# Loops written out and unread bfloat16 products on TensorE in the middle stage of a two-layer decoder kernel

### Which function is being tuned?

```python
x = x + lorentz_attention(ln(x))                    # 16 heads of 8, spike mask
x = x + cross_and_self_mha_lstm_ffn(ln(x), ctx)     # two attentions, LSTM over 64 steps, dense 128-512-128
x = x + moe_top1(ln(x))                             # 8 experts 128-256-128, one chosen, gelu
x = x + ttt_fast_weights(ln(x))                     # 16 heads of 64, chunks of 64 tokens, W and b updated per chunk
x = x + attention_layer(ln(x), ctx)                 # causal self attention, cross attention, dense 128-512-128
x = x + moe_top2(ln(x))                             # 8 experts 128-256-128, two chosen, relu
```

### Which lines change?

The four `Fori` loops become Python loops: the stages are written out into the program, one after the other, with constants where registers stood. And PE gets, in every middle stage, 34 products of 128 x 512 in bfloat16 whose result nobody reads: 3 after the last expert, 13 after the turn back, 3 after the turn of the normed tiles, all into bank 0, and 15 after the end of `fast_tensor`, into bank 7. No semaphore is added: the products stand between PE's own instructions, and nothing waits for them but what stands behind them on PE and the meeting of the engines at the stage's end.

```diff
--- before.py
+++ after.py
@@ -1239,7 +1239,7 @@
         S = Signals(nc, sems)
         first_stage(S, 0, None, None)
         first_stage(S, 1, 0, None)
-        with nc.Fori(0, GROUPS - 2) as g:
+        for g in range(GROUPS - 2):
             first_stage(S, g + 2, g + 1, g)
         first_stage(S, None, GROUPS - 1, GROUPS - 2)
         first_stage(S, None, None, GROUPS - 1)
@@ -1494,7 +1494,7 @@
             S = Signals(nc, sems)
             project_first(S)
             lstm_steps(S, 0, True, False)
-            with nc.Fori(1, SEQ // LSTM_UNROLL - 1) as i:
+            for i in range(1, SEQ // LSTM_UNROLL - 1):
                 lstm_steps(S, i * LSTM_UNROLL, False, False)
             lstm_steps(S, SEQ - LSTM_UNROLL, False, True)
             feed_last(S)
@@ -1822,6 +1822,11 @@
             mm = nc.tensor.matmul(bank(4)[0:PART_ROWS, t * P:(t + 1) * P], cw_parts[:, t, :, :], w["ident_bf16"][:, :],
                                   start=True, stop=True)
         mm.then_inc(S[f"{tag}_cw_turned"], 1)
+
+    def idle_products_tensor(b, count):
+
+        for n in range(count):
+            nc.tensor.matmul(bank(b), w["sel"][:, 0, :], w["fw_b_rows"][:, 0:512], start=True, stop=True)
 
     def expert_biases_tensor(pe, S, tag):
         pe.wait_ge(S[f"{tag}_cwT"], 2)
@@ -2311,10 +2316,14 @@
                         expert_in_tensor(pe, S, "moe0", e)
                     if e >= ahead:
                         expert_out_tensor(pe, S, "moe0", e - ahead)
+                idle_products_tensor(0, 3)
                 back_tensor(pe, S, "moe0", plans["moe0"].yT, 5)
+                idle_products_tensor(0, 13)
 
                 transpose_tiles(pe, S, "ln_unit", lambda t: GT * LN_TURN["ln4"] + t + 1, x_norm, bank(7), "ln4_turned")
+                idle_products_tensor(0, 3)
                 fast_tensor(pe, S, following is not None)
+                idle_products_tensor(7, 15)
 
             @block.scalar
             def _(act):
@@ -2379,7 +2388,7 @@
             def _(pool):
                 nc.gpsimd.tensor_copy(h_cur[:, :].rearrange("c (b s) -> c b s", s=SEQ), dense_T[:, 0:GB, :]).then_inc(S["h_cur"], 1)
         finish_phase(nc, S)
-        with nc.Fori(0, GROUPS - 1) as g:
+        for g in range(GROUPS - 1):
             middle_stage(S, g, g + 1)
         middle_stage(S, GROUPS - 1, None)
 
```

### Where does the old version spend its time?

One profiled execution on the slowest core, in us unless ns is written; L12 is line 12 of the kernel. 1 busy time (PEld: TensorE's weight loads), 2 busy tenths in 40 slices (PEclk: granted clock), 3 DMA queues, 4 the chain that ended last, 5 costly groups with the idle time before them and its releaser, 6 DMA issues. The chain is left out here.

```text
span 2763.6 us, 39791 instructions
## 1 busy us (share of the span) xinstructions
PE 2099.4 (76%) x15161; PEld 1297.9 (47%) x15161; DVE 1638.0 (59%) x3401; ACT 1116.2 (40%) x1915; POOL 675.8 (24%) x424
## 2 busy tenths in 40 slices
PE   2587877778789858687777778686868747878887
PEld 1465655655568734434344444444443424444443
DVE  3688778787435454646363645545464547766763
ACT  2476666677444423232323323232223223344432
POOL 1466554566200011203030302122120300000000
PEclk9777788876799969888888988898988868988999
DMA  2000000000050000000000000000000000000000
GB/s 65 5 4 6 6 6 4 5 3 7 1 140 1 1 1 1 2 0 1 1 1 1 1 1 1 1 0 1 0 0 0 1 8 4 8 15 8 8 4 8
DMA packets 40468, 22.77 MB, mean 8 GB/s; under 512 B 17648, under 2 KB 36896, under 8 KB 40352
## 3 DMA queue, kind: packets, MB, share of 16 engines
q1 hardware_dynamic: 40352, 21.10, 2.9%
HBM read 18.99 MB, written 2.10 MB: 8 GB/s over the span
## 5 line engine op out<-in xcount | busy, mean ns | idle before, releaser
L2292 POOL TENSOR_TENSOR arena<-arena,fw_g 128x1024 f32<-128x1024 f32 x32 | 75.4, 2356 | 655.1 <-DVE arena L2268 655.1
L1876 DVE TENSOR_TENSOR arena<-arena,lower_banks 128x512 f32<-128x512 f32 x96 | 66.1, 688 | 145.1 <-ACT arena L1864 140.7
L2444 DVE TENSOR_TENSOR arena<-arena,lower_banks 128x512 f32<-128x512 f32 x128 | 86.8, 683 | 96.1 <-ACT arena L2435 96.1
L2112 PE MATMUL upper_banks<-arena,fw_A 64*64 64x64 f32 x2048 | 86.8, 256 | 73.8 <-DVE arena L2259 73.8
L426 ACT ACTIVATE arena<-upper_banks 128x512 f32<-128x512 f32 x192 | 107.5, 593 | 84.1 <-PE upper_banks L397 53.3
L2435 ACT ACTIVATE arena<-lower_banks,moe_b 128x512 f32<-128x512 f32 x128 | 87.9, 687 | 122.6 <-PE lower_banks L2425 120.8
L539 POOL TENSOR_TENSOR score_mha<-score_mha,row_max_mha 128x1024 f32<-128x1024 f32 x64 | 121.5, 1904 | 55.8 <-DVE row_max_mha L477 55.8
L397 PE MATMUL upper_banks<-ident,score_mha 128*128 128x128 f32 x512 | 107.5, 356 | 29.5 <-ACT score_mha L523 15.0
L2425 PE MATMUL lower_banks<-c_xT,moe_w 128*128 128x512 f32 x256 | 129.4, 620 | 0.0
L2112 PEld LDWEIGHTS upper_banks<-arena,fw_A 64*64 64x64 f32 x2048 | 82.1, 168 | 95.2 <-issue 95.2
L2451 PE MATMUL upper_banks<-arena,moe_w 128*128 128x512 f32 x256 | 123.9, 598 | 3.7 <-DVE arena L2444 3.7
(11 more groups left out here) (447 smaller groups left out, 5441.5 us busy)
## 6 DMA issues: line engine op xcount, KB each, us to landing
ctx_cur<-in_ctx_dram SPq DMA_DIRECT2D x16, 256.0 KB, 2.9
moe_w<-in_L_ffn_W_dram SPq DMA_DIRECT2D x2, 1024.0 KB
out_dram<-arena SPq DMA_DIRECT2D x8, 256.0 KB, 2.3
arena<-in_mask_Bx1x1xS_ff_dram SPq DMA_DIRECT2D x16, 64.0 KB, 2.7
arena<-in_L_xattn_lstm_w_dram SPq DMA_DIRECT2D x1, 512.0 KB, 4.6
hid_w<-in_L_xattn_ffn_w_dram SPq DMA_DIRECT2D x2, 256.0 KB, 3.0
hid_w<-in_L_xattn_w_dram SPq DMA_DIRECT2D x2, 256.0 KB
fw_q<-in_L_attn_wq_dram SPq DMA_DIRECT2D x1, 512.0 KB
```

The costliest lines, as they stand in the source:

```text
L2112: mm = nc.tensor.matmul(pair[3][rows, h * TD:(h + 1) * TD], SA[rows, h, :], grad[rows, h * TD:(h + 1) * TD], start=False, stop=(b == 1 and ...
L2444: nc.vector.tensor_tensor(hid, hid, bank(ROW_BANK), ALU.mult).then_inc(S["moe1_scaled"], 1)
```

### How long did it take before?

| what | value |
|---|---|
| median of 3 runs | 2762.8 us |
| the profiled execution's own time | 2765.26 us |
| its span, first to last instruction | 2763.6 us |
| mean granted TensorE clock (share of 2.4 GHz) | 0.844 |
| PE busy | 2099.4 us, 76% |
| DVE busy | 1638.0 us, 59% |
| ACT busy | 1116.2 us, 40% |
| POOL busy | 675.8 us, 24% |

### Did it help?

The kernel now needs 1.8% less time.

The changed kernel takes 2714.86 us (median of 4 runs, 2713.86 to 2719.71), the kernel before beside it 2764.22 (2760.71 to 2768.31). The ratio is 0.9824, 95% interval 0.9806 to 0.9843: faster by 1.8%. The forecast was 2705 us (2684 to 2731), and faster with a chance of 0.95.

What follows compares the result with a forecast made beforehand. No engine near full; time lost in handing over, at PE's slow middle-loop branch and half-clock stretches. -25.5 + 4.6 - 10.5 - 18.2 - 8.5 = -58.1 us, from the median 2762.8 to 2705 us, range 2684 to 2731.

Steps and rivals of the forecast that it cites:

- products in the LayerNorm, eight stages: Products beside the LayerNorm keep PE's clock full from L2042 to ACT's square: 3.19 us a stage, -25.5 us.
- the 15 products' cost: At middle stages' ends, products finish 0.4 us after DVE in seven stages, 1.8 in the last: +4.6 us.
- what they buy at the next start: The 15 products leave PE warmer at the next stage's start: 1.5 us for each of seven stages, -10.5 us.
- stall and loop ends, middle phase: Writing out the middle loop removes the slow-branch stall, 18.2 us, and loop-end losses of 0.43 us a branch.
- loop ends elsewhere: First phase, LSTM and second phase: 0.43 us saved per backward branch, exits at 0.3 us.
- clock phase: Stage starts move the half-clock stretches in the chunk steps: 1.7 us each, not sized, 10 us allowed.
- Turns two to six had a slow branch, the seventh did not: Middle loop: the seventh turn's 146.85 us taken as a turn without the stall, so 18.2 us falls away.
- still a pause of over 3 us with only L1822 in it: Between the 15 products and L1828: half clock may follow, so 1.7 of the 3.1 us a stage stays lost.
- The clock falling at L2042 all the same: Rival: behind the LayerNorm's turning the clock still falls, the -25.5 is lost, 2730 us; chance 0.14.
- The stall that stays: Rival: the 3.4 us belong to a middle stage's end, not the branch; 18.2 us stays, 2723 us; chance 0.07.
- PE waiting for its code: Rival: written-out loops need some 37 packets fetched, each stopping PE 3.2 us: +118, 2823 us; chance 0.04.
- second to seventh middle stage at about 142 us: Sign that the forecast is right: these stages fall from 146.85 us to about 142, the last to about 139.

Runs made afterwards that it cites:

- direct pair: The changed kernel without the 15 products at each middle stage's end, set beside the change: 2716.28 us against 2714.86.
- head: Changed kernel with 5 products between the turn of the weights and the experts' bias product, and 12 instead of 15 at the stage's end: 2709.96 us.
- all pauses: Loops written out; 62 products in the chunks, 5 at the middle stage's start, transposes in the LayerNorm, 12 products at the stage's end: 2684.27 us, ratio 0.9746 to the kernel before.
- run of transposes: Changed kernel with 6, 26 and 6 float32 transposes replacing the 3, 13 and 3 products in LayerNorm's pauses: 2715.37 us, ratio 0.9836 to the kernel before.

### Why was the prediction right, and where not?

The forecast's -58.1 us stands against -51.3 between the two profiled executions.

| step | forecast | measured |
|---|---|---|
| products in the LayerNorm, eight stages | -25.5 | -24.2 (8 x 3.03) |
| the 15 products' cost | +4.6 | +5.0 |
| what they buy at the next start | -10.5 | -0.7 against before, -2.7 against the run without them, -2.5 to -6.7 over all profiles |
| stall and loop ends, middle phase | -21.1 (18.2 + 6 x 0.43 + 0.3) | -20.2 (PE's first instructions, summed over eight stages) |
| loop ends elsewhere | -5.6 | -2.7 in the first loop, -1.2 in the second phase |
| clock phase | 10 either way | chunk steps -2.3, last two first-phase stages -3.1, LSTM -2.1 (1.0 of it PE starting earlier behind its loop's branches) |

*The LayerNorm's products* did what was said, at the size said: the experiment with the loops alone keeps the 6.43 us of waiting, the change has 3.40.

*The loops*: the stall sat at the branch and went with it. "Turns two to six had a slow branch, the seventh did not" was the right reading; the seventh turn is the one that fetched no code. The forecast saw that the middle turns fetch anew, but took the seventh turn's fast branch for a sign that the stall might belong to the stage's end. Why its code had stayed is open: the same loop, with as many instructions, fetched in all six turns of the run with the lengthened first loop.

*The step that failed* is "I take 1.5 for each of the seven stages" for what the 15 products buy. In the direct pair they buy 0.4 us a stage, over all profiles 0.4 to 1.0, about what they cost. The prediction saw the pause behind the meeting ("still a pause of over 3 us with only L1822 in it") and priced it too low: with it filled as well, the seven starts take 5.5 (head) and 4.7 us (all pauses) less than the change's.

*The cost of the end* came as worked out, 0.47 and 1.73 for 0.4 and 1.8. Not foreseen: with the loops written out, three or four of the seven stage ends come some 0.3 us later, with or without products (2.05 to 2.13 us from DVE's end to the meeting instead of 1.77, where no product ends later), about 1 us.

*The rivals.* The clock falling at L2042 all the same did not come in the change's profile; one of its grounds, that transposes count as a pause, fell with the run of transposes. In a weaker form it is real: 5 of 40 turns. The stall that stays, and PE waiting for its code, did not come: six and seven packets a stage go by, and PE starts 0.12 us behind the meeting.

*The gains by chance*: the last two first-phase stages took 131.4 us instead of 134.6 here, and 131.3 to 137.6 in the experiments that add nothing there. That is the spread between executions, and the 3.1 us are not counted to the change. Without them and the chunk steps' 2.3 the drop would have been some 46 us, 12 short of the forecast and still inside its range: part of the closeness is luck. The sign "second to seventh middle stage at about 142 us" came out at 143.4 to 143.8, by about the missing 1.1 of the 15 products and the later stage ends.

### What carries over to other kernels?

In this kernel a hardware loop's branch took 0.2 us where the turn behind it fetched no code and 3 to 4 us where it did: look at each engine's branch rows and at the instruction packets of a turn, and shorten the turn or write it out. Where an engine's clock falls in a pause and its work behind the pause is on the path, unread work in the pause pays, whether product or transpose, if it ends before what the engine waits for. Where another pause followed before the work, it bought about what it cost. Size each filled pause by itself, since most of a half-clock stretch may lie beside other engines' work.

### What was not expected of the hardware?

- The jump of PE's branch from 0.2 to over 3 us between turns of 1612 and 1620 instructions, and with 1620 both, by whether the turn fetched code.
- In turns with equal instructions the clock fell 0.99 to 1.09 us behind the beginning of L2047 in 5 of 40, and not in the others; why was not settled.
- Transposes held the clock as well as products did.
